# Cross-attention: value products and sums of all heads in one run, operands restacked by batch, projections moved half a round earlier

## The chip, the cores and the metric

The kernel runs on one core of a Trainium2 chip. The metric is the device time of one execution in microseconds (us). Engines: PE is TensorE, DVE is VectorE, ACT is ScalarE, POOL is GpSimd; SP only issues transfers.

## What is computed

Three layers, each added to its input and followed by a layer norm, over 32 sequences of 128 tokens of 128 values: a state-space layer (SSD), cross-attention to `ctx_1024`, and a layer of 8 experts of which each token uses 2. The change is in the second layer and in its joints with the other two. Cut to what matters:

```python
xq, xk, xv = (proj(q, wq), proj(k, wk), proj(v, wv))      # 16 heads of 8
scores = jnp.einsum('bhqd,bhkd->bhqk', xq, xk) / math.sqrt(HD)
scores = jnp.where(causal[None, None], scores, -jnp.inf)
probs = jax.nn.softmax(scores.astype(jnp.float32), axis=-1).astype(xq.dtype)
out = jnp.einsum('bhqk,bhkd->bhqd', probs, xv)
return jnp.einsum('bsd,ed->bse', out.transpose(0, 2, 1, 3).reshape(bsz, seqlen, DM), wo)
...
x = _layernorm(x + _L0_attn_ref(x, ...))
x = _layernorm(x + _L0_xattn_ref(x, ctx_1024, ctx_1024, ...))
x = _layernorm(x + _L0_ffn_ref(x, ...))
```

## The kernel before

The program has one hand-written list of instructions for each engine; the lists meet only at semaphores, so the order within an engine is what the code says. The 32 sequences go in 16 pairs. `pairs` runs the SSD stage, one `body` a pair. `rounds_of_pairs` runs attention: in round n, `half(n, p, turn, j, has)` is called for j = 0 and 1, one batch of 128 tokens each, p being the parity of n. `has(k)` says whether pair n + k exists: a round works on several pairs at once, from the projections of pair n + 2 to the routing of pair n − 2.

For a batch, PE first forms the scores of four groups of four heads (`scores`, L810 to L826: a mask matmul L821 and one matmul a head L824); DVE takes each group's maxima (`reduce_max`, L1399), writes them as bf16 parts (`split_max`), PE transposes these (`turn_max`, L831), DVE copies them back (`copy_nmT`). Half a round later PE forms the scores again, transposed and with the negative maximum added (`scores_T`, L844 to L849), ACT takes the exponentials (`exps`, L1141), and PE multiplies them by the values (`values`, L859), in strips of 32 columns of the array for four heads at a time. v carries a column of ones, so its strips hold the sums of the exponentials too; `copy_att` (L1147) copies the strips to memory, `sums` (L871) spreads the sums over the columns by one matmul, `invert` takes 1/sum as Ln and Exp, `normalise` (L1423) multiplies and `out_proj` (L877) applies wo in four matmuls; `residual` (L1428), layer norm and routing follow (`copy_row` L1161, `turn_x2` L887, `logits`, `counts`, `route_*`, and `scatter` L627 of the rows to `slots` in DRAM by POOL).

The scores are matmuls in bf16 with q and k each in three bf16 parts, nine products stacked over 72 rows (`stack`). To get there, `front_tr` (L698) transposes x and context of a pair, `front_qk` (L705) and `front_v` (L710) project, `split_qk` (L1360 to L1364) makes the parts, and SP's `restack` (L431 to L446) writes them to a scratch in DRAM (five transfers) and loads the stacks from it (six). The loads wait for `t_ps`, the transposed scores of the pair that last used this stack. SP's own order is, in each round, `load_a` (L421; x and context of pair n + 2) and then `restack` of pair n + 2. `front_tr` and `front_qk` of pair n + 2 stand in half j = 1 on PE; the very first, of pair 0, stand in the last body of the SSD stage.

At the joint to the experts, `pad_experts` (L330) writes 128 rows of padding behind each expert's last row, on SP and on ACT, from places counted on the chip. `turn_experts` (L1201) meanwhile turns the experts' weights. The last stage loads the two parts of each token (`load_y`), adds, normalises (L1234 on ACT) and stores the result from SP.

## Time and profile before

| what | us |
|---|---|
| median of 3 runs (885.2, 887.69, 889.18) | 887.69 |
| the profiled execution, its own time | 886.96 |
| span of that profile | 885.2 |
| PE busy in it | 734.6 (83%) |
| mean granted PE clock | 0.927 of full |

The span is from the first to the last record. All other times in this document that belong to the kernel before are places in that span or durations in it.

### The profile page before, as it was taken

What the parts mean: (1) busy time and instruction counts of PE and PEld (TensorE: products, weight loads), DVE (VectorE), ACT (ScalarE), POOL (GpSimd) and SP (SyncE); (2) the same over time, 40 slices, a digit from 0 to 9 for tenths busy, and PEclk for the clock granted to TensorE, in tenths of its full rate; (3) what the DMA queues carried; (4) which work ended last, traced back from release to release, by engine and by line L of the source; (5) the groups of instructions that cost most, each with busy time, mean ns of one, the idle gap of its engine ahead of it and who ended that gap; (6) DMA issues with size and microseconds to landing.
All of it is one profiled execution on the core that took longest, in us unless ns stands there. A gap on an engine that the chain in (4) does not pass through costs nothing.

```text
span 885.2 us, 20564 instructions
## 1 busy us (share of the span) xinstructions
PE 734.6 (83%) x6238; PEld 591.1 (67%) x6302; DVE 499.4 (56%) x1730; ACT 399.2 (45%) x957; POOL 295.0 (33%) x468
## 2 busy tenths in 40 slices
PE   5999998973878789898888888976599999999950
PEld 5988888872555566666665666545488888888840
DVE  4666676672445566666566666647444444444536
ACT  2444444440334444444444454544455555555525
POOL 8455665650000212222121222235033333333433
PEclk9999999995799999999999999997799999999985
DMA  5000000006444444444444444306411111111128
GB/s 173 3 15 12 0 0 0 0 25 149 82 75 90 102 102 99 103 85 90 88 89 91 90 102 97 67 22 202 110 46 42 45 44 42 42 45 44 39 84 223
DMA packets 101896, 63.29 MB, mean 71 GB/s; under 512 B 8280, under 2 KB 98400, under 8 KB 101856
## 3 DMA queue, kind: packets, MB, share of 16 engines
q1 hardware_dynamic: 96928, 53.53, 26.7%
q0 software_dynamic: 4352, 8.99, 3.5%
q8 instruction: 22, 0.36, 0.2%
q10 hardware_dynamic: 576, 0.27, 0.2%
q14 instruction: 18, 0.15, 0.1%
HBM read 40.06 MB, written 20.53 MB: 68 GB/s over the span
## 4 chain that ended last, share of the span: by engine, by line
PE 54%; DMA 17%; SPq 10%; DVE 10%; issue 5%; ACT 2%; DVEq 0%; POOL 0%; ACTq 0%; POOLq 0%
PE bank L1003 12%; DMA a_in<-in_ctx_dram 11%; PE bank L1019 7%; SPq L446 5%; PE bank L1010 4%; PE bank L739 3%; PE bank L720 3%; PE bank L705 3%; PE bank L824 2%; PE bank L859 2%; SPq L428 2%; DMA stack<-scr 2%; PE bank L877 2%; PE bank L848 2%; PE bank L844 2%
## 5 line engine op out<-in xcount | busy, mean ns | idle before, releaser
L1399 DVE TENSOR_REDUCE mx<-bank 128x4 f32<-128x512 f32 x128 | 87.4, 690 | 127.4 <-PE bank L824 125.7
L326 POOL TENSOR_TENSOR spare_pool<-minus_half 1x1 f32<-1x1 f32 x88 | 16.1, 183 | 294.2 <-DVE slot_i L1474 170.3
L1003 PE MATMUL bank<-w_all,xeh 128*128 x288 | 109.1, 420 | 0.0
L1141 ACT ACTIVATE pT<-bank 128x512 f32<-128x512 f32 x128 | 74.8, 598 | 64.9 <-PE bank L849 64.9
L649 POOL DMA_INDIRECT parts<-y_out,part_i x72 | 70.8, 983 | 31.8 <-issue 30.4
L848 PE MATMUL bank<-stack 72*128 72x128 bf16 x512 | 77.9, 229 | 1.7 <-issue 0.5
L849 PE MATMUL bank<-nm_T,sel_max 128*128 128x128 bf16 x512 | 77.9, 229 | 0.0
L1019 PE MATMUL bank<-w_all,hT 128*128 x576 | 76.3, 275 | 0.9 <-DVE y_out L1571 0.9
L1019 PEld LDWEIGHTS bank<-w_all,hT 128*128 128x128 f32 x576 | 70.0, 192 | 1.3 <-issue 1.3
L627 POOL DMA_INDIRECT slots<-row,slot_i x64 | 64.5, 1007 | 19.0 <-issue 18.7
L824 PE MATMUL bank<-stack 72*128 72x128 bf16 x512 | 53.4, 230 | 16.9 <-DMA stack<-scr 11.9
L1564 DVE TENSOR_TENSOR hid<-sg,bank 128x512 f32<-128x512 f32 x72 | 49.5, 688 | 29.4 <-ACT sg L1220 26.5
L849 PEld LDWEIGHTS bank<-nm_T,sel_max 128*128 128x128 bf16 x512 | 52.8, 103 | 17.2 <-issue 3.3
L1003 PEld LDWEIGHTS bank<-w_all,xeh 128*128 128x128 f32 x288 | 54.8, 190 | 11.0 <-issue 0.5
L1225 ACT ACTIVATE hT<-bank 128x512 f32<-128x512 f32 x72 | 43.0, 597 | 41.4 <-PE bank L1010 41.4
L824 PEld LDWEIGHTS bank<-stack 72*128 72x128 bf16 x512 | 42.8, 104 | 21.6 <-issue 7.2
L1003 PE MATMUL bank<-w_all,xel 128*128 x144 | 56.9, 395 | 0.0
L859 PE MATMUL bank<-pT,v_pad 128*32 128x128 f32 x1024 | 55.0, 287 | 0.0
L603 POOL TENSOR_TENSOR v_eps<-mv,eps_pool 128x2 f32<-128x2 f32 x32 | 6.3, 198 | 142.5 <-DVE mv L1340 142.5
L848 PEld LDWEIGHTS bank<-stack 72*128 72x128 bf16 x512 | 52.4, 102 | 0.0
L1010 PE MATMUL bank<-ident,hid 128*128 128x128 f32 x288 | 44.0, 275 | 8.2 <-issue 8.2
L1010 PEld LDWEIGHTS bank<-ident,hid 128*128 128x128 f32 x288 | 34.3, 140 | 22.5 <-issue 15.4
(261 smaller groups left out, 1899.5 us busy)
## 6 DMA issues: line engine op xcount, KB each, us to landing
stack<-scr SPq DMA_DIRECT2D x96, 192.0 KB
scr<-qk_part SPq DMA_DIRECT2D x48, 128.0 KB, 2.4
xs_in<-slots SPq DMA_DIRECT2D x72, 65.0 KB, 1.8
y_in<-parts SPq DMA_DIRECT2D x16, 256.0 KB, 5.0
x_nat<-in_x_dram SPq DMA_DIRECT2D x8, 256.0 KB, 5.5
a_in<-x_nat SPq DMA_DIRECT2D x16, 128.0 KB, 7.1
a_in<-in_ctx_dram SPq DMA_DIRECT2D x16, 128.0 KB, 6.5
scr<-qk_part SPq DMA_DIRECT2D x32, 64.0 KB, 2.1
```

Of the source, the lines that this page charges most:

```text
L627: nc.gpsimd.indirect_dma_start(out=slots, out_offset=bass.IndirectOffsetOnAxis(ap=slot_i[p][:, 2 * j + k:2 * j + k + 1], axis=0), in_=row[ ...
L649: nc.gpsimd.indirect_dma_start(out=parts, out_offset=bass.IndirectOffsetOnAxis(ap=part_i[q][:, 0:1], axis=0), in_=y_out[q][:, :], in_offse ...
L824: last = pe.matmul(b[:, q * P:(q + 1) * P], stack[p][0][:, h, j * S:(j + 1) * S], stack[p][1][:, h, j * S:(j + 1) * S], start=False, stop= ...
L848: pe.matmul(o, stack[p][1][:, h, j * S:(j + 1) * S], stack[p][0][:, h, j * S:(j + 1) * S], start=False, stop=False)
L849: last = pe.matmul(o, sel_max[:, h, :], nm_T[j][:, :], start=False, stop=(q == HG - 1))
L859: last = pe.matmul(bank[6][32 * q:32 * q + 32, g * P:(g + 1) * P], v_pad[p][j][:, HG * g + q, :], pT[j][:, g, q * P:(q + 1) * P], start=Tr ...
L1003: last = pe.matmul(b[:, :], xx[q][:, :], mine[:, w + part, :], start=(z_ == 0), stop=(z_ == 2))
L1010: last = pe.transpose(bank[3][:, c * P:(c + 1) * P], hid[q % 2][:, c * P:(c + 1) * P], ident[:, :])
L1019: last = pe.matmul(bank[4][:, 0:D], hT[q % 2][:, c * P:(c + 1) * P], mine[:, 0, c * P:(c + 1) * P], start=(c == 0), stop=(c == FC - 1))
L1141: nc.scalar.activation(pT[j][:, g, :], bank[4 + g % 2][:, :], ACT.Exp, scale=HD ** -0.5).then_inc(p_r, 1)
L1399: nc.vector.tensor_reduce(mx[j][:, HG * g:HG * g + HG], bank[2 + g % 2][:, :].rearrange("p (h k) -> p h k", h=HG), AX_X, ALU.max).then_inc ...
L1564: nc.vector.tensor_tensor(hid[q % 2][:, :], sg[q % 2][:, :], bank[2][:, :], ALU.mult).then_inc(m_hid, 1)
```

## The change

- Values and sums of all four groups are one run of 32 strip matmuls (16 with `v_pad`, 16 with `ones_pad`), behind all exponentials of a batch. They give the sums already spread over the columns, so `copy_att` and `sums` go, inversion and division run over 128 columns, not 512, and `out_proj` is one matmul with the plain wo. Its padded copy (16 transfers by SP) goes; the columns of wq and wk are permuted.
- The scratch has rows of 256 bytes, `spread` writes it in five transfers, and `restack` loads one batch's half of the stacks in six transfers with rows of 4 KB. It waits only for the transposed scores of that batch. SP's list is now: spread, restack of batch 0, `load_a` of the pair after the next, restack of batch 1.
- `front_tr` and `front_qk` move from half j = 1 to the end of half j = 0, `front_v` to j = 1 for the next pair. Pairs 0 and 1 are projected in the last two bodies of the SSD stage.
- On DVE `split_qk`, the layer norm's statistics and its normalisation stand between the reduces of half j = 1, and `route_top` between those of j = 0. `turn_x2` stands behind the first score group of half j = 0. The maxima have two parts, not three, and their transpose has another bank.
- All rows of `slots` are filled with padding by SP at the start (nine transfers of 18.1 MB in all), and `pad_experts` goes.
- In the last stage each partition takes four neighbouring tokens (2 KB in one piece, before 512 B), eight buffers take turns instead of four, and ACT issues the stores.

The diff, cut:

```diff
-        sel_sum = sb("sel_sum", [P, P])
+        ones_pad = sb("ones_pad", [P, HG * VW])
...
-        qk_part = [sb(f"qk_part{p}", [P, NPART, 2, 2 * S], BF16) for p in range(2)]
+        qk_part = [sb(f"qk_part{p}", [P, 2, 2, NPART, S], BF16) for p in range(2)]
         qk_rest = sb("qk_rest", [P, 2, 2 * S])
-        v_pad = [[sb(f"v_pad{p}{j}", [P, HEADS, 32]) for j in range(2)] for p in range(2)]
+        v_pad = [[sb(f"v_pad{p}{j}", [P, HG, HG * VW]) for j in range(2)] for p in range(2)]
...
-        att = [sb(f"att{j}", [P, HG * P]) for j in range(2)]
-        inv = [sb(f"inv{j}", [P, HG * P]) for j in range(2)]
-        scr = [nc.dram_tensor(f"scr{p}", (HEADS, 5, HD, 2, 2 * S), BF16, kind="Internal").ap() for p in range(2)]
+        att = [sb(f"att{j}", [P, P]) for j in range(2)]
+        inv = [sb(f"inv{j}", [P, P]) for j in range(2)]
+        scr = [nc.dram_tensor(f"scr{p}", (2, 2 * 5, HD * HEADS, S), BF16, kind="Internal").ap() for p in range(2)]
...
-            sp.wait_ge(s_wTr, 4)
-            sp.wait_ge(s_pool, POOLN)
-            for h in range(HEADS):
-                g, q = divmod(h, HG)
-                sp.dma_start(wo_pad[32 * q:32 * q + HD, g, :], wx_T["wo"][HD * h:HD * h + HD, :]).then_inc(s_wop, 16)
+            sp.wait_ge(c3, C2N)
+            for e in range(NE):
+                sp.dma_start(slots[e * CAP:(e + 1) * CAP, :].rearrange("(b p) w -> p b w", p=P),
+                             pad_rows[:, e:e + 1, :].to_broadcast([P, CAP // P, WIDE])).then_inc(pad_w, 16)
+            sp.dma_start(slots[PAD_ROW:PAD_ROW + NE * P, :].rearrange("(b p) w -> p b w", p=P), pad_rows[:, NE:2 * NE, :]).then_inc(pad_w, 16)
...
-                    sp.wait_ge(ln_d, n + 1)
-                else:
-                    sp.wait_ge(ln_d, NPAIR)
+                if isinstance(n, int):
+                    sp.wait_ge(ln_d, min(n + 1, NPAIR))
+                if not isinstance(n, int) or n >= 2:
...
+            def spread(n, p, k):
...
                 sp.wait_ge(q_st, 3 * n + 3)
                 w = scr[p]
-                for i in range(NPART):
-                    sp.dma_start(w[:, i, :, :, :].rearrange("h d a s -> h d (a s)"),
...
-                                 qk_part[p][:, i, :, :].rearrange("q a s -> q (a s)")).then_inc(scr_w[p], 16)
-                for i in range(2):
-                    sp.dma_start(w[:, NPART + i, :, 1, :], qk_part[p][:, i, 1, :]).then_inc(scr_w[p], 16)
+                sp.dma_start(w[0, 0:2 * NPART, :, :].rearrange("i r s -> r i s"),
+                             qk_part[p][:, 0, :, :, :].rearrange("r j i s -> r (j i) s")).then_inc(scr_w[p], 16)
+                for j in range(2):
+                    for slot, parts_ in ((0, NPART), (NPART, 2)):
+                        sp.dma_start(w[1, 5 * j + slot:5 * j + slot + parts_, :, :].rearrange("i r s -> r i s"),
+                                     qk_part[p][:, 1, j, 0:parts_, :]).then_inc(scr_w[p], 16)
                 sp.wait_ge(scr_w[p], k * 80 + 80)
+            def restack(n, p, j):
                 if not isinstance(n, int) or n >= 2:
-                    sp.wait_ge(t_ps, 8 * n - 8)
+                    sp.wait_ge(t_ps, 8 * n - 12 + 4 * j)
                 for s_ in range(NPART):
-                    for a, first in ((0, 0), (1, s_)):
-                        sp.dma_start(stack[p][a][24 * s_:24 * s_ + 24, :, :],
-                                     w[:, first:first + NPART, :, a, :].rearrange("h i d s -> (i d) h s")).then_inc(st_ld[p], 16)
+                    for a, first in ((0, NPART * j), (1, 5 * j + s_)):
+                        sp.dma_start(stack[p][a][24 * s_:24 * s_ + 24, j, :, :],
+                                     scr[p][a, first:first + NPART, :, :].rearrange("i (d h) s -> (i d) h s", h=HEADS)).then_inc(st_ld[p][j], 16)
             load_a(0, 0)
             load_a(1, 1)
-            restack(0, 0, 0)
-            def half(n, p, turn, j, has):
-                if j == 0 and has(0) and has(2):
+            def through_dram(n, p, k):
+                spread(n, p, k)
+                restack(n, p, 0)
+                if not isinstance(n, int) or n + 2 < NPAIR:
                     load_a(n + 2, p)
-                if j == 1 and has(2):
-                    restack(*pair_at(n, p, turn, 2))
+                restack(n, p, 1)
+            through_dram(0, 0, 0)
...
+            with sp.Fori(1, NPAIR // 2 - 1) as i:
+                through_dram(i * 2, 0, i)
+                through_dram(i * 2 + 1, 1, i)
+            through_dram(NPAIR - 2, 0, NPAIR // 2 - 1)
+            through_dram(NPAIR - 1, 1, NPAIR // 2 - 1)
...
+                sp.wait_ge(sc_d[k], 16 * 4 * NPAIR // 2)
...
@@ -495,21 +496,16 @@
             for q in range(DEPTH):
                 sp.wait_ge(p_sc[q], 16 * NTILE // DEPTH)
...
             def load_y(g):
-                wait(sp, f_c, g - NQ + 1)
                 for k in range(TOPK):
-                    sp.dma_start(y_in[g % NQ][:, k, :, :], by_token[:, k, g * 4:g * 4 + 4, :]).then_inc(f_ld[g % NQ], 16)
+                    sp.dma_start(y_in[g % NQ][:, k, :, :], by_token[:, k, g, :, :]).then_inc(f_ld[g % NQ], 16)
...
-            for g in range(NG):
-                sp.wait_ge(f_n, g + 1)
-                sp.dma_start(out_rows[:, g * 4:g * 4 + 4, :], f_o[g % NQ][:, :, :]).then_inc(f_w[g % NQ], 16)
-            for q in range(NQ):
-                sp.wait_ge(f_w[q], 16 * NG // NQ)
+            sp.wait_ge(f_w, 16 * NG)
...
+                pe.transpose(bank[6][:, 2 * P:2 * P + P // 2].bitcast(BF16), nm_part[j][:, :, :].rearrange("p i h -> p (i h)"),
...
-            def values(n, p, j, g):
+            def values(n, p, j):
                 m = n * 2 + j
-                pe.wait_ge(p_r, m * 4 + g + 1)
-                if g == 0:
-                    pe.wait_ge(v_r, n + 1)
-                    wait(pe, att_r, m)
+                pe.wait_ge(p_r, m * 4 + 4)
+                pe.wait_ge(v_r, n + 1)
+                wait(pe, an_r, m)
                 for q in range(HG):
-                    last = pe.matmul(bank[6][32 * q:32 * q + 32, g * P:(g + 1) * P], v_pad[p][j][:, HG * g + q, :],
-                                     pT[j][:, g, q * P:(q + 1) * P], start=True, stop=True)
-                if g == HG - 1:
-                    last.then_inc(pv_ps, 1)
-            def sums(n, j):
-                m = n * 2 + j
-                pe.wait_ge(att_r, m + 1)
-                wait(pe, ln_x, (m + NPAIR * 2))
-                if j == 0:
-                    wait(pe, rt, (n - 2) * RT + 10 if not isinstance(n, int) or n >= 2 else 0)
-                pe.matmul(bank[7][:, :], sel_sum[:, :], att[j][:, :], start=True, stop=True).then_inc(z2_ps, 1)
+                    for g in range(HG):
+                        pe.matmul(bank[6][32 * g:32 * g + 32, 0:P], v_pad[p][j][:, g, 32 * q:32 * q + 32],
+                                  pT[j][:, g, q * P:(q + 1) * P], start=(q == 0), stop=(q == HG - 1))
+                for q in range(HG):
+                    for g in range(HG):
+                        last = pe.matmul(bank[6][32 * g:32 * g + 32, P:2 * P], ones_pad[:, 32 * q:32 * q + 32],
+                                         pT[j][:, g, q * P:(q + 1) * P], start=(q == 0), stop=(q == HG - 1))
+                last.then_inc(pv_ps, 1)
             def out_proj(n, j):
                 m = n * 2 + j
                 pe.wait_ge(an_r, m + 1)
-                for g in range(HG):
-                    last = pe.matmul(bank[7][:, 0:D], att[j][:, g * P:(g + 1) * P], wo_pad[:, g, :], start=(g == 0), stop=(g == HG - 1))
-                last.then_inc(o2_ps, 1)
+                wait(pe, ln_x, (m + NPAIR * 2))
...
+                pe.matmul(bank[7][:, 0:D], att[j][:, :], wx_T["wo"][:, :], start=True, stop=True).then_inc(o2_ps, 1)
...
-                def V_(g):
-                    if cur:
-                        values(n, p, j, g)
+                fronts = j == 0 and has(2) and has(0)
+                S_(0)
+                if j == 0 and has(-2):
+                    turn_x2(n - 2, p)
                 T_(0)
-                if j == 1 and has(2):
-                    front_tr(*pair_at(n, p, turn, 2))
-                S_(0)
+                S_(1)
                 if j == 1 and has(-2):
                     counts(n - 2, p)
-                T_(1)
-                if j == 1 and has(2):
-                    front_qk(n + 2, p)
-                S_(1)
-                if bef:
-                    sums(bn, bj)
-                if j == 0 and has(-2):
-                    turn_x2(n - 2, p)
-                V_(0)
-                S_(2)
                 if j == 0 and has(-2):
                     logits(n - 2, p)
+                T_(1)
+                if j == 1 and has(1) and has(-1):
+                    front_v(n + 1, 1 - p)
+                S_(2)
+                if bef:
+                    values(bn, (1 - p) if j == 0 else p, bj)
+                S_(3)
+                if fronts:
+                    front_tr(*pair_at(n, p, turn, 2))
                 T_(2)
-                V_(1)
-                if j == 1 and has(2):
-                    front_v(n + 2, p)
-                S_(3)
                 T_(3)
-                V_(2)
+                if fronts:
+                    front_qk(n + 2, p)
                 if bef:
                     out_proj(bn, bj)
                 if nxt:
                     turn_max(np_, nj)
-                V_(3)
...
                 act.wait_ge(pv_ps, m + 1)
-                wait(act, o2_ps, m - 1)
-                nc.scalar.activation(att[j][:, :], bank[6][:, :], ACT.Copy).then_inc(att_r, 1)
-            def invert(n, j):
-                m = n * 2 + j
-                act.wait_ge(z2_ps, m + 1)
-                nc.scalar.activation(inv[j][:, :], bank[7][:, :], ACT.Ln).then_inc(lnz, 1)
+                wait(act, an_r, m - 1)
...
                 last.then_inc(f_n, 1)
+                act.wait_ge(f_n, g + 1)
+                act.dma_start(out_rows[:, g, :, :], f_o[q][:, :, :]).then_inc(f_w, 16)
...
                     reduce_max(np_, nj, 0)
+                if j == 1 and has(-1):
+                    ln_stats(n - 1, 1 - p, NPAIR)
                 if j == 1 and has(-2):
                     route_count(n - 2, p)
+                if j == 1 and has(2) and has(0):
+                    split_qk(n + 2, p)
                 if nxt:
                     reduce_max(np_, nj, 1)
-                if j == 1 and has(2):
-                    split_qk(n + 2, p)
+                if j == 0 and has(-2):
+                    route_top(n - 2, p)
                 if nxt:
                     reduce_max(np_, nj, 2)
+                if j == 1 and has(-1):
+                    ln_norm(n - 1, 1 - p, NPAIR)
+                if nxt:
+                    reduce_max(np_, nj, 3)
                 if bef:
                     normalise(bn, bj)
                 if nxt:
-                    reduce_max(np_, nj, 3)
                     split_max(np_, nj)
                     copy_nmT(np_, nj)
-                if j == 1 and has(-1):
-                    ln_norm(n - 1, 1 - p, NPAIR)
                 if bef:
                     residual(bn, bp, bj)
                 if j == 1 and has(-2):
                     route_rows(*pair_at(n, p, turn, -2))
                 if j == 0 and has(-2):
-                    route_top(n - 2, p)
                     route_hot(n - 2, p)
-                if j == 0 and has(-1):
-                    ln_stats(n - 1, 1 - p, NPAIR)
```

On PE, the middle of half j = 0 in the steady loop. In these lists an ISA or REGISTER_ALU row only waits or counts, and "waits" names semaphores. The strips of one group stand between score groups (before):

```order
L824 MATMUL bank<-stack 128x128 x4
L866 ISA
L318 REGISTER_ALU [waits att_r]
L871 MATMUL bank<-att,sel_sum 128x512 [waits ln_x]
L318 REGISTER_ALU [waits row_copied]
L887 MATMUL bank<-ident,row 128x128 [waits v_r]
L887 MATMUL bank<-ident,row 128x128
L854 REGISTER_ALU
L856 REGISTER_ALU [waits p_r]
L859 MATMUL bank<-pT,v_pad 32x128 [waits att_r,v_r]
L859 MATMUL bank<-pT,v_pad 32x128 x3
L817 REGISTER_ALU
```

After, the same half with its third and fourth score group:

```order
L823 MATMUL bank<-mask_q,ident_bf 128x512 [waits red]
L826 MATMUL bank<-stack 128x128 x4
L855 ISA
L860 MATMUL bank<-pT,v_pad 32x128 [waits an_r,v_r,p_r]
L860 MATMUL bank<-pT,v_pad 32x128 x15
L864 MATMUL bank<-pT,ones_pad 32x128 x16
L322 REGISTER_ALU
L823 MATMUL bank<-mask_q,ident_bf 128x512 [waits red]
L826 MATMUL bank<-stack 128x128 x4
L689 ISA
L322 ISA [waits v_r,a_loaded0]
```

The sums matmul L871 and its wait for `att_r` are gone; sixteen value strips and sixteen strips of ones follow each other, and `front_tr` (L696 after) stands behind the last score group of this half. `turn_x2` has left this place.

On SP, one round of the loop, before:

```order
L429 ISA
L429 DMA a_in<-in_ctx_dram 128x2x128
L434 ISA
L437 DMA scr<-qk_part 16x8x512 [waits q_split]
L437 DMA scr<-qk_part 16x8x512 x2
L440 DMA scr<-qk_part 16x8x256 x2
L441 ISA
L443 ISA [waits scratch_written0]
L446 DMA stack<-scr 24x16x256 [waits t_ps]
L446 DMA stack<-scr 24x16x256 x5
```

After, one pair of the loop:

```order
L430 DMA scr<-qk_part 128x6x128 [waits q_split]
L434 DMA scr<-qk_part 128x3x128
L434 DMA scr<-qk_part 128x2x128
L434 DMA scr<-qk_part 128x3x128
L434 DMA scr<-qk_part 128x2x128
L436 ISA
L441 ISA [waits scratch_written0]
L444 DMA stack<-scr 24x2048 [waits t_ps]
L444 DMA stack<-scr 24x2048 x5
L421 REGISTER_ALU
L422 ISA [waits tr_ps]
L422 DMA a_in<-x_nat 128x256
```

The load of `a_in` follows the first six stack loads, which wait for one batch, and is followed by six more.

On DVE, half j = 1, before:

```order
L1340 BN_AGGR mv<-stats 128x2 x2
L1398 ISA
L1399 TENSOR_REDUCE mx<-bank 128x4 [waits s_ps0]
L1460 TENSOR_TENSOR pos<-bank,base 128x16 [waits r_cnt]
L1436 REGISTER_ALU
L1462 TENSOR_TENSOR base<-bank,base 128x8 [waits rt_chain]
L1436 REGISTER_ALU
L1399 TENSOR_REDUCE mx<-bank 128x4 [waits s_ps1,rt_chain]
L1358 REGISTER_ALU
L1360 TENSOR_TENSOR qk_rest<-bank,qk_part 128x512 [waits qa_r]
```

After:

```order
L1399 ISA [waits rt_chain]
L1400 TENSOR_REDUCE mx<-bank 128x4 [waits s_ps0]
L1333 ISA
L1334 BN_STATS stats<-xr 128x6 [waits ln_x]
L1333 REGISTER_ALU
L1334 BN_STATS stats<-xr 128x6 [waits ln_x]
L332 MEMSET spare_dve 1x1 [waits ln_s]
L1337 BN_AGGR mv<-stats 128x2 x2
L1460 TENSOR_TENSOR pos<-bank,base 128x16 [waits r_cnt]
L1436 REGISTER_ALU
L1462 TENSOR_TENSOR base<-bank,base 128x8 [waits rt_chain]
L1436 REGISTER_ALU
```

Between the first reduce (the row ahead of these) and the second now stand the layer norm's statistics, the counts and the split, of which the last row is the beginning.

## Rows read from the trace of the kernel before

**Rows 1.** Windows of the span: start:end, us, busy by engine (PE, PEld, DVE, ACT, POOL), clock, DMA, GB/s

```profile
0.00:190.00 190.00, 167.60 (x1285) 160.04 (x1287) 120.49 (x357) 84.04 (x226) 113.45 (x192) 1.00 0.08 24
190.00:218.24 28.24, 10.18 (x60) 8.06 (x61) 12.93 (x39) 4.99 (x11) 5.43 (x9) 0.68 0.55 122
218.24:581.50 363.26, 315.33 (x3309) 218.80 (x3369) 214.61 (x764) 160.25 (x353) 67.89 (x93) 0.92 0.43 90
...
377.38:382.05 4.67, 4.45 (x31) 3.68 (x33) 0.94 (x3) 1.24 (x3) 0.43 (x1) 0.63 0.00 0
```

**Rows 2.** PE's `turn_max`: busy, first to last start

```profile
L831 PE MATMUL bank<-ident_bf,nm_part x32: 219/219/287, 218.2 to 581.5; 128*128 128x128 bf16 x32
```

**Rows 3.** The chain that ended last, a round of attention: start, us, what

```profile
370.80 6.44 DMA a_in<-in_ctx_dram
...
377.38 0.93 PE bank L698 x4
...
380.57 1.21 PE bank L705 x4
...
382.22 0.91 PE bank L871 x2
383.13 0.36 PE bank L859 x8
...
385.07 0.64 PE bank L710 x4
...
387.20 1.09 PE bank L877 x8
```

**Rows 4.** Waits: us, times, longest

```profile
PE bank L698 <- DMA a_in<-in_ctx_dram: 38.8, 14, 4.7
```

**Rows 5.** Timeline of SP's queue: start, us

```profile
384.83 1.86 SPq L437 DMA_DIRECT2D scr<-qk_part  x3
386.73 1.25 SPq L440 DMA_DIRECT2D scr<-qk_part  x2
389.55 3.13 SPq L446 DMA_DIRECT2D stack<-scr  x6
```

**Rows 6.** Timeline of PE, in brackets the idle time before and its releaser

```profile
388.12 0.22 PE L831 MATMUL bank<-ident_bf,nm_part 128*128 128x128 bf16 x1
...
397.13 0.22 PE L831 MATMUL bank<-ident_bf,nm_part 128*128 128x128 bf16 x1
...
210.33 0.63 PE L824 MATMUL bank<-stack 72*128 72x128 bf16 x4 [11.90 <-DMA stack<-scr]
...
626.74 0.66 PE L966 MATMUL bank<-ident,w_nat 128*128 128x128 f32 x2 [5.04 <-DVE w_all L1516]
```

**Rows 7.** Timeline of DVE

```profile
188.31 0.60 DVE L1353 TENSOR_SCALAR x_nat<-xr,mv,r_ln 128x128 f32<-128x128 f32 x2
...
193.97 0.69 DVE L1364 TENSOR_TENSOR qk_part<-qk_rest,qk_part 128x512 bf16<-128x512 f32 x1
...
595.99 0.29 DVE L1428 TENSOR_TENSOR xr<-x_nat,bank 128x128 f32<-128x128 f32 x1 [1.25 <-PE bank L877]
```

**Rows 8.** DMA issues: times, size, median us to landing

```profile
scr<-qk_part SPq DMA_DIRECT2D x48, 128.0 KB, 2.4
...
slots<-pad_rows SPq DMA_DIRECT2D x1, 520.0 KB, 6.5
```

**Rows 9.** Timeline of ACT

```profile
389.40 0.42 ACT L1161 ACTIVATE row<-x_nat 128x256 f32 x1 [1.82 <-DVE x_nat L1353]
...
625.20 1.09 ACT L1201 ACTIVATE w_all<-bank 128x512 fp32r<-128x512 f32 x2 [8.19 <-issue]
```

**Rows 10.** Costliest groups: busy, mean ns, idle before

```profile
L1399 DVE TENSOR_REDUCE mx<-bank 128x4 f32<-128x512 f32 x128 | 87.4, 690 | 127.4 <-PE bank L824 125.7
```

**Rows 11.** DMA queues: packets, MB, share of 16 engines

```profile
q1 hardware_dynamic: 96928, 53.53, 26.7%
```

**Rows 12.** Timeline of POOL

```profile
34.17 2.04 POOL L579 TENSOR_TENSOR ua<-upto,dt_parts 128x512 fp32r<-128x512 f32 x2 [6.80 <-DVE dt_parts L1297]
```

More of the change, by code:

```diff
@@ L471, in _ @@
                     load_w(k, e)
-            rounds_of_pairs(sp, half)
-            for i in range(1, 4):
-                last_half(half, i)
+            with sp.Fori(1, NPAIR // 2 - 1) as i:
[3 more added lines that the diff above has]
+            through_dram(NPAIR - 1, 1, NPAIR // 2 - 1)
             hand_over(sp)
@@ L802, in body @@
                 yy(n, p, 1)
+                if nxt and not nxt2:
+                    front_tr(0, 0, 0)
                 oo(n, p, 0)
@@ L805, in body @@
                     front_x(n + 1, 1 - p, 1)
+                if nxt and not nxt2:
+                    front_qk(0, 0)
+                    front_v(0, 0)
                 oo(n, p, 1)
@@ L823, in scores @@
                     h = HG * g + q
-                    last = pe.matmul(b[:, q * P:(q + 1) * P], stack[p][0][:, h, j * S:(j + 1) * S], stack[p][1][:, h, j * S:(j + 1) * S],
+                    last = pe.matmul(b[:, q * P:(q + 1) * P], stack[p][0][:, j, h, :], stack[p][1][:, j, h, :],
                                      start=False, stop=(q == HG - 1))
@@ L1121, in body @@
                 sq_step(n, 1)
+                if nxt and not nxt2:
+                    copy_aT(0, 0)
                 if nxt2:
@@ L1126, in body, with copy_v @@
                     xdt_step(n + 1, 1 - p, 1)
+                if nxt and not nxt2:
+                    first_part(0, 0, 0)
+                    copy_v(0, 0)
+                if not nxt:
+                    copy_v(1, 1)
+            def copy_v(n, p):
+                act.wait_ge(v_ps, n + 1)
+                if isinstance(n, int) and n == 0:
+                    act.wait_ge(s_pool, POOLN)
+                for j in range(2):
+                    last = nc.scalar.activation(v_pad[p][j][:, :, :].rearrange("p g (q c) -> p g q c", c=VW)[:, :, :, 0:HD],
+                                                bank[0][:, j * P:(j + 1) * P].rearrange("p (g q d) -> p g q d", g=HG, d=HD), ACT.Copy)
+                last.then_inc(v_r, 1)
             pairs(act, body)
             nc.scalar.preload_act_table_set("natural_log_exp_and_others")
-            def copy_v(n, p):
-                act.wait_ge(v_ps, n + 1)
-                for j in range(2):
-                    last = nc.scalar.activation(v_pad[p][j][:, :, 0:HD],
-                                                bank[0][:, j * P:(j + 1) * P].rearrange("p (h d) -> p h d", d=HD), ACT.Copy)
-                last.then_inc(v_r, 1)
             def exps(n, j, g):
@@ L1182, in half @@
                     nc.scalar.activation(x2T[p][:, :], bank[0][:, 0:2 * S], ACT.Copy).then_inc(r_T, 1)
+                if cur:
+                    exps(n, j, 0)
+                    exps(n, j, 1)
+                if j == 1 and has(1) and has(-1):
+                    copy_v(n + 1, 1 - p)
                 if bef:
                     invert(bn, bj)
+                if j == 0 and has(2) and has(0):
+                    copy_aT(n + 2, p)
                 if cur:
@@ L1390, in body @@
                     ln_norm(n - 1, 1 - p, 0)
+                if nxt and not nxt2:
+                    split_qk(0, 0)
                 o_step(n, p, 1)
@@ L1503, in half @@
                 if j == 0 and has(-2):
-                    route_top(n - 2, p)
                     route_hot(n - 2, p)
-                if j == 0 and has(-1):
-                    ln_stats(n - 1, 1 - p, NPAIR)
             dve.wait_ge(c3, C2N)
```

168 lines of the change are left out of this document (76 added, 92 removed).

## The prediction, made before the changed kernel ran

> **What bounds the kernel now.** I read the span by stages first [rows 1]: the SSD stage fills 190 us, a start of attention 28.24, its steady rounds 363.26, the hand-over to the experts, the experts' tiles, which the change leaves alone, and the tail follow. TensorE (PE) is busy for 315.33 of the 363.26, at a granted clock of 0.92. So what can move is the start, the rounds, the hand-over and the tail.
>
> The rounds: one transpose of the maxima (`turn_max`, L831) marks each half. 32 of them, the first at 218.2, the last at 581.5 [rows 2], make 31 halves in 363.3 us: 11.72 each, 23.44 a round. The chain of waits shows which wait ends last [rows 3]: `front_tr`, four transposes of `a_in`, begins at 377.38, when the transfer of the context rows has landed; that transfer began at 370.80. The waits say the same of all rounds: 38.8 us of PE stand before L698 for it [rows 4], 2.7 in each of 14. On SP's queue [rows 5] five writes to scratch take 1.86 + 1.25 to issue, six stack loads 3.13 behind them, and `load_a` stands behind these in the program. The stack loads wait until the transposed scores of the pair are done, so `a_in` is asked for late in the half that needs it. The stall is paid twice: in the 4.67 us behind it PE runs at 0.63 [rows 1], not far above the lower of its two levels, 1.2 of 2.4 GHz. A half without that stall, from turn_max at 388.12 to the next at 397.13 [rows 6], takes 9.01.
>
> **Start of attention.** Now `split_qk(0)` ends at 194.66 (193.97 + 0.69) [rows 7], five writes and six loads follow, PE stands 11.90 us for the last of them until 210.33 [rows 6], and another 7.91 go until the first turn_max at 218.24, with projections of pair 1 in between. After: pair 0 is split one body earlier, behind the normalisation that ends there at 188.91 (188.31 + 0.60) [rows 7]. Its three operations take about 2.0, and the added projections lengthen that body by a microsecond or so; I put the split's end at 192.2. From there the writes take 3.1 to issue and 2.4 to land [rows 8], six loads of half the size 3.1 to issue and some 2.5 to land: about 203. Four score groups with no projection between them, the split and the transposition: 4.5 (7.91 less 3.4, an estimate for L705 and L710 from their 1.85 in the rounds [rows 3], doubled nearly for the low clock). First turn_max at 207.5: **−10.5**; bounds −4 (the writes land 2.5 later, all loads as slow as now, less the earlier split) to −14 (no lengthening).
>
> **Rounds.** PE's own need of a round: (363.26 − 38.8 − 29)/15.5 = 19.1, where 29 is the 8% that the clock took. The pieces, two halves of 9.01 plus 0.93 (L698), 1.21 (L705) and 0.64 (L710) [rows 3], make 20.8 with a part of it at the low clock. I take 19.7, between the two. What the change does to each half, with durations from the chain [rows 3]: the sums matmul goes (−0.91, L871 at 382.22); out_proj is one matmul for four (1.09 → 0.27: −0.82); value strips were four times 0.36 and are now 32 matmuls, eight times: +1.44. Of the price of four strips no row shows another order of issue; below it is bounded by one full-width f32 matmul, 1.09/4 = 0.27, above by no overlap, about 1.1 for four; I take 0.36, the same instruction. So −0.29 a half, −0.6 a round: 19.1.
>
> The `a_in` wait: `load_a(n+2)` now stands ahead of the second restack, whose loads are the ones that wait for scores; it waits for `front_tr(n)` and two completions long done, and its data are used a round later. I cost it at nothing; its cover is more than 15 us. Two things are late next. `turn_x2` now stands right behind S_(0) at the top of half j=0 and waits for `copy_row` on ScalarE, whose four steps begin with 0.42 at 389.40 behind the normalised `x_nat` [rows 9]: about 0.75 a round. And VectorE: in half j=1 four reduces of 0.69 [rows 10], three split operations of 0.69 [rows 7], the layer-norm statistics (0.95) and normalisation (0.60, 188.31) and the counts, the division and the split of the maxima (1.2) make 7.6 that go ahead of turn_max, plus 1.5 to 3 carried in from the half before: 9.1 to 10.6 against PE's 9.6 in that half. I put 0.35 on it. Round 19.1 + 1.1 = 20.2, half 10.1; 31 × (11.72 − 10.1) = **−50**. The bounds: strips at 0.27 and no new wait give 9.2 (−78); strips at 1.1 would give 13 (+40), but the row of 0.36 for the same shape is nearest and I leave that end to the rivals. The rows that copy, invert and normalise (512 to 128 wide) get off ACT and VectorE and are worth nothing by themselves while PE sets the half.
>
> **Scratch writes at 256 bytes.** 2,048 packets a pair for 640. Queue q1 took 26.7% of 16 engines' span for 96,928 packets [rows 11], 0.267 × 16 × 885.2/96,928: 39 ns each, so 5.0 us of 16 engines instead of 1.6, beside a DMA share of 0.43. From the end of the split to the loaded stack: 3.1 issue + 2.4 to 5 + 3.1 + 3 = 11.6 to 14.2. The split ends 5.3 into half j=1 and its stack is wanted in S_(0) of the next round's half j=1, a round of 20.2 on: latency hides up to 14.7. I cost it at nothing, with 0.5 to 3 us of slack. **Rule against the change.** The Trainium skill's page "DMA: Bandwidth & Descriptors", section "Specifications", gives 512 B as the least transfer for line rate, below it the engine does a read-modify-write. No run here shows a 256 B row to scratch; were each such row dearer by that, the time would be that of rival (d).
>
> **Cold start** after the shorter start: +1. **Drain.** From the last turn_max at 581.5 to the last residual at 595.99 [rows 7] and its layer norm lie 17.3 us; four value runs, copies and sums in a row become one, with a 128-wide inversion: **−5** (−2 to −8).
>
> **Hand-over.** Four of the pad transfers are issued by ACT, which is idle 8.19 around them before its next copy at 625.20 [rows 9]; behind it PE is idle 5.04 before the next transposes at 626.74 [rows 6]. All of it goes: **−7** (−3 to −10). It is replaced by 18.1 MB written at the start: 34,816 rows of 520 B, by 39 ns and 16 engines 85 us, queued behind weights from some 27 us on, done near 110 us. POOL fills the rows for it among its constants, ahead of the 6.80 in which it waits for VectorE before its first product L579 [rows 12]. Its cover is the SSD stage with a DMA share of 0.08. Bound: 34 blocks at the 6.5 us that 520 KB took in the kernel before [rows 8], one after the other, 221 us; then load_a(0) behind them on the same queue is late by 60.
>
> **Tail.** 512 B runs become 2 KB, buffers no longer wait; but ACT issues eight stores (about 0.4 to 0.6 each, as a write to scratch takes of its queue, 1.86/3 [rows 5]) between its copies, where SP issued them beside it: **−1** (−4 to +2).
>
> Sum: −10.5 − 50 + 1 − 5 − 7 − 1 = −72.5. The profiled execution took 886.96 (span 885.2), the median of the runs 887.69, 0.73 above. 886.96 − 72.5 = 814.5, **815** by the median.
>
> **The rivals.**
> (a) *The forecast*, its own range 803 to 828: 0.50.
> (b) *Strips cheaper in one run.* 32 strips follow each other, where now runs of four stand between full-width score groups. If a change of shape costs PE something, it is now paid once a half, not four times: strips at 0.27 instead of 0.36, −0.72 a half. In half j=1 VectorE takes over, so only half of it counts: 16 × 0.72 = 11.5 less, 803. For it: in the chain the first strips after full-width work have no gap of their own that I could see, so it speaks weakly. 0.15. The Trainium skill's "TensorEngine Tiling (Array Packing)", section "Key Properties", says that changing the tiling mode drains the engine; that would lie on this side.
> (c) *A VectorE or latency chain takes the place of the wait.* Reduce, split, transpose, copy, scores, exps, values, inversion, division, projection are one loop; if reduces fall behind by 1 us a half, as 10.5 + 0.7 of VectorE in j=1 and the waits in j=0 allow, halves are 11.2: −16 instead of −50, 849. VectorE is busy 214.61 of 363.26, which speaks against. 0.20.
> (d) *Slower: the scratch loop becomes the bound.* Place: writes of 256 B between split and stack load. Price: the round is 20.2 for a latency up to 14.7 and grows one for one beyond; with 23.5 of gain outside the rounds (10.5 + 5 + 7 + 1), less 1, the kernel is slower than before from a round of 23.44 + 22.5/15.5 = 24.9, a latency of 19.4. If the 256 B packets cost three times the 39 ns and are not shared out well (the q write lands 12 instead of 2.4), latency is 22, round 27.5: 887 + 15.5 × 4.1 − 22.5 = 928. For: no row shows such rows; against: the traffic is light. 0.05 on that side, 0.05 between (830 to 892).
> (e) *Pads delay the start*, by the bound above: +60, 875. For it the size, against it the low share at that time. 0.05.
>
> **The numbers.** Likeliest 815. The range for 8 in 10 goes from 793 (b with a start at its better bound) to 858 (c and a part of d). 0.5%, 4.4 us, is about the least that a measurement of this kernel tells from no change: faster 0.93 (a, b, c, e and 0.03 of d's milder half), same 0.02 (the rest of that half), slower 0.05 (d).
>
> **What will show it.** Right: no wait before front_tr, turn_max every 10.1, a granted clock near 1.0 in the rounds, the first turn_max at about 207, pads done by 110, no 5 us gap in PE before the experts. Each step is wrong by itself: strips dearer than 0.36; waits of PE on VectorE's maxima or of S_(0) on the stack (c, d); `load_a(0)` later than the SSD stage's end (e). The forecast fails as a whole if halves stay above 11.

## The result and the profile after

The changed kernel takes 767.4 us (median of 4 runs, 766.92 to 767.93); the kernel before took 887.52 beside it. The ratio is 0.8648 (95% interval 0.8628 to 0.8669): 120 us faster. The forecast was 815, the range 793 to 858. The direction was right and the size was not; the time lies below the range.

The windows of the changed kernel, cut at the first and the last `turn_max`, answer to [rows 1] (columns as there), and the row of L834 to [rows 2]:

```profile
190.00:204.90 14.90, 6.75 (x46) 5.08 (x45) 11.44 (x35) 3.04 (x6) 5.84 (x10) 0.83 0.72 168
204.90:471.30 266.40, 250.14 (x4003) 207.27 (x4064) 190.06 (x744) 130.58 (x323) 66.13 (x93) 0.99 0.50 127
```

```profile
L834 PE MATMUL bank<-ident_bf,nm_part x32: 219/227/288, 204.9 to 471.3; 128*128 128x128 bf16 x32
```

The rounds take 266.4 us, not 363.26: 8.59 a half, 17.2 a round. PE is now busy for 94% of them at a granted clock of 0.99. What it still waits for in the rounds is little (waits of PE; us in all, times, longest):

```profile
PE bank L826 <- DVE mx L1400: 4.2, 10, 0.6
PE bank L884 <- ACT row L1163: 3.9, 9, 0.8
PE bank L826 <- issue: 3.2, 20, 0.2
```

For the joints, three rows of PE and one of SP of the kernel before that were not shown: the last rows' transposes by `turn_x2`, the first transposes of an expert's rows, and the first load of the last stage.

```profile
602.92 0.69 PE L887 MATMUL bank<-ident,row 128*128 128x128 f32 x2 [0.94 <-ACT row L1162]
...
632.37 0.31 PE L977 MATMUL bank<-ident,xs_in 128*128 128x128 f32 x1 [2.84 <-DMA xs_in<-slots]
...
856.78 12.79 SPq L504 DMA_DIRECT2D y_in<-parts  x16
```

The same places after:

```profile
489.76 0.69 PE L884 MATMUL bank<-ident,row 128*128 128x128 f32 x2 [1.13 <-ACT row L1163]
...
512.26 0.30 PE L968 MATMUL bank<-ident,xs_in 128*128 128x128 f32 x1 [0.48 <-DMA xs_in<-slots]
...
737.76 8.11 SPq L504 DMA_DIRECT2D y_in<-parts  x16
```

Each stage is a difference of such places, and together they are the 119.6 us between the spans (885.2 and 765.6):

| stage | forecast | measured |
|---|---|---|
| up to the first turn_max (218.2, 204.9) | −10.5 | −13.3 |
| rounds (363.3, 266.4), with the cold start | −49 | −96.9 |
| last turn_max to last turn_x2 (21.4, 18.5) | −5 | −3.0 |
| from there to the first expert tile (29.5, 22.5) | −7 | −7.0 |
| experts (224.4, 225.5) | 0 | +1.1 |
| last stage (28.4, 27.8) | −1 | −0.6 |

So nearly all of the miss lies in the rounds: a round of 17.2 where 20.2 was forecast. The start's 2.8 more and the drain's 2.0 less nearly cancel.

### The profile page after: what moved, and what is told of

Its sections match the earlier page's. It is cut to its first block, busy times and chain, and to the rows that moved or that the text cites. A ratio compares the mean times of both kernels' runs of the same rounds, so it can differ in the third digit from the quotient of the medians.

```text
span 765.6 us, 22082 instructions
## 1 busy us (share of the span) xinstructions
PE 666.7 (87%) x7006; PEld 579.1 (76%) x7070; DVE 469.3 (61%) x1697; ACT 368.6 (48%) x925; POOL 289.7 (38%) x456
## 4 chain that ended last, share of the span: by engine, by line
PE 67%; DVE 13%; issue 8%; ACT 5%; DMA 3%; SPq 1%; DVEq 1%; ACTq 0%; POOL 0%; POOLq 0%
PE bank L994 13%; PE bank L1010 8%; PE bank L1001 5%; PE bank L848 3%; PE bank L741 3%; PE bank L722 3%; PE bank L849 3%; PE bank L826 3%; PE bank L860 3%; PE bank L844 2%; PE bank L864 2%; DVE xr L1343 2%; PE bank L778 2%; ACT f_o L1229 2%; DVE stats L1334 2%
## 5 line engine op out<-in xcount | busy, mean ns | idle before, releaser
L1147 ACT ACTIVATE pT<-bank 128x512 f32<-128x512 f32 x128 | 76.4, 597 | 70.6 <-PE bank L849 66.6
L848 PE MATMUL bank<-stack 72*128 72x128 bf16 x512 | 73.7, 221 | 2.2 <-issue 0.2
L849 PE MATMUL bank<-nm_T,sel_max 128*128 128x128 bf16 x512 | 73.6, 221 | 0.0
L625 POOL DMA_INDIRECT slots<-row,slot_i x64 | 62.7, 979 | 19.5 <-issue 19.2
L849 PEld LDWEIGHTS bank<-nm_T,sel_max 128*128 128x128 bf16 x512 | 50.6, 99 | 15.6 <-issue 0.6
L826 PE MATMUL bank<-stack 72*128 72x128 bf16 x512 | 50.8, 222 | 9.8 <-DVE mx L1400 4.2
L826 PEld LDWEIGHTS bank<-stack 72*128 72x128 bf16 x512 | 40.4, 99 | 16.2 <-issue 1.4
L1001 PEld LDWEIGHTS bank<-ident,hid 128*128 128x128 f32 x288 | 34.3, 140 | 22.5 <-issue 15.4
L848 PEld LDWEIGHTS bank<-stack 72*128 72x128 bf16 x512 | 50.4, 98 | 0.3
L1209 ACT ACTIVATE xeh<-bank 128x128 fp32r<-128x128 f32 x72 | 20.0, 277 | 60.3 <-DVE y_out L1572 58.8
## 6 DMA issues: line engine op xcount, KB each, us to landing
slots<-pad_rows SPq DMA_DIRECT2D x8, 2145.0 KB, 31.9
```

The costliest lines, as they stand in the source:

```text
L625: nc.gpsimd.indirect_dma_start(out=slots, out_offset=bass.IndirectOffsetOnAxis(ap=slot_i[p][:, 2 * j + k:2 * j + k + 1], axis=0), in_=row[ ...
L826: last = pe.matmul(b[:, q * P:(q + 1) * P], stack[p][0][:, j, h, :], stack[p][1][:, j, h, :], start=False, stop=(q == HG - 1))
L848: pe.matmul(o, stack[p][1][:, j, h, :], stack[p][0][:, j, h, :], start=False, stop=False)
L849: last = pe.matmul(o, sel_max[:, h, :], nm_T[j][:, :], start=False, stop=(q == HG - 1))
L1001: last = pe.transpose(bank[3][:, c * P:(c + 1) * P], hid[q % 2][:, c * P:(c + 1) * P], ident[:, :])
L1147: nc.scalar.activation(pT[j][:, g, :], bank[4 + g % 2][:, :], ACT.Exp, scale=HD ** -0.5).then_inc(p_r, 1)
```

## The experiments

Differences in us are medians against the 767.4 of the changed kernel, which ran beside the kernel before only for the result above. The experiments ran at other times, with medians of the kernel before from 885.55 to 886.95, so a difference of 2 or 3 us is not told from none. Line numbers are those of each run's own kernel.

### Where the wait for `a_in` led

The forecast began from the wait of `front_tr` for `a_in`. One edit of the kernel before (run e1) takes that wait away:

```diff
                 sp.wait_ge(scr_w[p], k * 80 + 80)
+                if not isinstance(n, int) or 1 <= n < NPAIR - 1:
+                    load_a(n + 1, 1 - p)
                 if not isinstance(n, int) or n >= 2:
                     sp.wait_ge(t_ps, 8 * n - 8)
...
-                if j == 0 and has(0) and has(2):
-                    load_a(n + 2, p)
...
```

> The kernel before with one thing of the change: SP issues load_a of the next pair between the scratch writes and the stack loads that wait for scores. Theory: the wait before front_tr (38.8 us in all) and the low clock behind it go and nothing takes their place: a round falls from 23.44 to about 20.0 (two halves of 9.01 and projections of 2.0 at the high clock), 15.5 x 3.4 = -53, 835 us, and the rounds end at about 20.0, not at the 17.2 of the changed kernel, because PE's own work is unchanged. Rival 1: the wait was nearly all of it: the round comes close to 17.5 and the time to 795. Rival 2: another latency takes the place of the wait: less than -25.

Measured: 881.89, ratio 0.996 (0.9927 to 0.9994). Rival 2 was right. The waits of PE in the rounds, and pieces of the chain through one of them:

```profile
PE bank L830 <- DMA stack<-scr: 35.3, 13, 3.8
```

```profile
376.02 0.39 PE bank L830 x4
...
380.15 0.69 DVE qk_rest L1366
...
381.33 0.70 DVE qk_part L1370
...
384.58 2.06 DMA scr<-qk_part
...
386.66 0.07 SPq L428
...
387.50 0.45 SPq L429
...
390.77 7.89 DMA stack<-scr
...
399.01 0.39 PE bank L830 x4
```

The 38.8 us before `front_tr` [rows 4] became 35.3 before the scores, which now wait for their stack. The chain shows why. The scores of a pair start at 376.02; behind them on PE come the projections of the next pair; their split ends at 382.03 (381.33 + 0.70), and its stack is there at 399.01. That is a loop: o = 6.0 from the scores' start to the split's end and L = 17.0 from there through scratch make 22.99, 0.45 below the 23.44 that the `a_in` wait showed; the rounds take 357.4/15.5 = 23.06 on average. A chain of waits names only the longer of two loops. But 1.3 us of this L (386.66 to 387.95, L428 and L429) are the issue of `load_a`, which the edit itself puts between the writes and the stack loads. So the loop that lay hidden in the kernel before was nearer 21.7 (an estimate, 22.99 less 1.3), and the edit lengthened it as it took the wait away. No run has the one without the other.

### What cut the loop

Three runs put back one piece of the change each, and two put back a pair of them. First (e5) the place of the projections, half a round later as before (on PE, with the copies and the split behind them):

```diff
-                fronts = j == 0 and has(2) and has(0)
+                fronts = j == 1 and has(2) and has(0)
                 S_(0)
+                if fronts:
+                    front_tr(*pair_at(n, p, turn, 2))
...
                     front_v(n + 1, 1 - p)
+                if fronts:
+                    front_qk(n + 2, p)
```

> The changed kernel with front_tr, front_qk, their copies and the split back in the second half of half j = 1 (after S_(0) and T_(1)), half a round later; all else as changed. Theory, from the run with the earlier a_in: a round cannot be shorter than L + o, L from the end of the split to the stack in memory, o from the start of half j = 1 to the end of the split. Before: L = 17.0, o = 6.0, 23.0. Changed: L = 9.7 (2.6 + 1.4 + 2.4 + 3.3), o = 4.9, below PE's 17.2. Here o = 7: 16.7, still just below, so 767 to 775, and the place of the projections alone is worth little. Rival: the place is what broke the loop, and the round goes back towards 21 to 23: 830 to 860.

Measured: 770.41, +3, as the theory had it (rounds of 269.8/15.5 = 17.4). Then (e6) the rows of scratch, 512 bytes apart so that a load reads 256 bytes at a time (the three reads and writes of `scr` take `0:S` of a row):

```diff
-        scr = [nc.dram_tensor(f"scr{p}", (2, 2 * 5, HD * HEADS, S), BF16, kind="Internal").ap() for p in range(2)]
+        scr = [nc.dram_tensor(f"scr{p}", (2, 2 * 5, HD * HEADS, 2 * S), BF16, kind="Internal").ap() for p in range(2)]
...
```

> The changed kernel with scratch rows 512 bytes apart, so that each stack load reads pieces of 256 bytes (384 a load, as many as before) in place of 4 KB; the same bytes. Theory (round = L + o where that is over 17.2): the last load then lands some 8 us after its issue as in the kernel before, L about 15, o = 4.9, a round of about 20: +40, 807 (797 to 815). Rival: the path through scratch has slack at any row size and only PE's work counts: within 5 of 767.

Measured: 780.56, +13 and not +40. The loads land sooner than assumed. The long waits for stacks stand at the start of attention (4.63, 1.39 and 7.88 us at 201.68, 208.14 and 240.12, where the changed kernel has 2.23 and 0.58); behind them the rounds have only two more, 1.5 us in all. L was put too high, at the 15 of a whole pair's bytes. Both edits together (e7):

> Both: late projections and loads in pieces of 256 bytes. Theory: L about 15, o about 7, a round of 22: +75, 842 (825 to 860), more than the sum of the two alone, since each uses up the slack of the other. Rival (only PE's work counts): within 10 of 767.

Measured: 803.38, +36, more than 3 + 13, so they share slack, and less than the +75 forecast. Two rows of PE, one round apart:

```profile
320.79 0.60 PE L823 MATMUL bank<-mask_q,ident_bf 128*128 128x512 bf16 x1 [2.14 <-DMA stack<-scr]
...
341.03 0.39 PE L823 MATMUL bank<-mask_q,ident_bf 128*128 128x512 bf16 x1 [1.09 <-DMA stack<-scr]
```

The split in between (its last step starts at 328.43 and takes 0.69) ends at 329.12: o = 8.3, L = 11.9, 20.2 for this round; not every round is held (300.3/15.5 = 19.4 on average). This o went into the next two expectations. The third piece (e9) is the refill by batch: the first scores wait for both batches' stacks again.

```diff
                     pe.wait_ge(st_ld[p][j], k * 96 + 96)
+                    if j == 0:
+                        pe.wait_ge(st_ld[p][1], k * 96 + 96)
```

> The changed kernel, but the first scores of a pair wait for the stacks of both its batches, as before, not for those of the first. Theory (round = L + o where that is over PE's 17.2): the second batch's loads are issued behind load_a and land some 5 us later, so L grows from about 10 to 14.5; o is 4.9: 19.4 a round, 15 x 2.2 = +33, 800. Rival: six loads of 4 KB rows land so soon that both batches are there in time: within 5 of 767.

Measured: 798.55, +31, with rounds of 290.1/15.5 = 18.7 in the profiled execution, the fastest of four (793.40). And with the late projections (e10):

> The same, and the projections half a round later as in the run e5. Theory: o is 8.3, as in the run with both late projections and small rows, L 14.5: a round of 22.8, close to the 23.06 of the kernel before with its early a_in, 15 x 5.6 = +84, 851: what held the kernel before was the whole pair's stacks behind late projections. Rival: +33 of e9 and +3 of e5 simply add, 803.

Measured: 860.98 (ratio to before 0.9722, 0.9686 to 0.9758), +94, where 31 and 3 add to 34. One round of it, PE and the last step of the split on DVE:

```profile
331.44 0.61 PE L825 MATMUL bank<-mask_q,ident_bf 128*128 128x512 bf16 x1 [4.84 <-DMA stack<-scr]
...
354.39 0.39 PE L825 MATMUL bank<-mask_q,ident_bf 128*128 128x512 bf16 x1 [3.39 <-DMA stack<-scr]
```

```profile
339.49 0.69 DVE L1365 TENSOR_TENSOR qk_part<-qk_rest,qk_part 128x512 bf16<-128x512 f32 x1
```

o = 340.18 − 331.44 = 8.7 and L = 354.39 − 340.18 = 14.2: 22.95, and 353.2/15.5 = 22.8 on average (profiled execution 854.76). As in e1, `load_a` stands ahead of the loads that are awaited, here those of the second batch. The window of these rounds has PE's clock at 0.87, where the kernel before had 0.92 and the changed kernel has 0.99:

```profile
207.30:560.50 353.20, 279.36 (x4003) 227.91 (x4064) 192.22 (x744) 130.49 (x323) 66.28 (x93) 0.87 0.37 94
```

So all the arithmetic of the new attention, with only the whole pair's stacks awaited behind late projections, is back near the round of the kernel before (23.4). The refill by batch is nearly enough by itself (+3 with late projections), the earlier projections by themselves leave +31, and without both the loop is the bound; of the 96.9 us that the rounds gained, 86.8 are lost again (353.2 − 266.4).

### What PE pays for strips

The run of strips was broken seven times in half of the halves (e2), and as a control the same seven matmuls, with the same wait for a free bank, were put ahead of it (e3).

```diff
+                def full():
+                    if j == 1:
+                        pe.matmul(bank[1][:, 0:8], ident_bf[:, :], ones_rows[:, 0:8], start=True, stop=True)
...
                                   pT[j][:, g, q * P:(q + 1) * P], start=(q == 0), stop=(q == HG - 1))
+                    full()
```

> The changed kernel; in half of the halves (16) the run of 32 strips is broken seven times by a full-width matmul of 8 columns into a free bank. Theory: four strips between full-width matmuls cost some 0.13 us more than four strips inside a run (0.36 against about 0.23), so 16 x 7 x (0.13 + 0.03 for the matmul itself) = +18 us, 785. Rival: the break itself costs nothing and the strips are cheaper for another reason (fewer places, an earlier pT): the same as the run with the seven matmuls ahead, about +3.

> The control to the run that is broken: the same seven full-width matmuls in the same 16 halves, all ahead of the 32 strips, which stay one run. Theory: seven matmuls of 8 columns cost about 0.2 us together: +3 us at most, 770. Rival (the matmuls and their wait cost, not the breaks): as much as the broken run.

Measured: 794.01 broken and 768.69 ahead; the same work, 25.3 us apart, 0.226 a break (16 × 7). The timeline of PE shows both kinds of run in the broken kernel (f32 strips have two records each):

```profile
328.79 1.08 PE L867 MATMUL bank<-pT,v_pad 128*32 128x128 f32 x32
329.69 1.06 PE L872 MATMUL bank<-pT,ones_pad 128*32 128x128 f32 x32
...
337.53 0.43 PE L867 MATMUL bank<-pT,v_pad 128*32 128x128 f32 x8
337.88 0.18 PE L863 MATMUL bank<-ones_bf,ident_bf 128*128 128x8 bf16 x1
337.99 0.43 PE L867 MATMUL bank<-pT,v_pad 128*32 128x128 f32 x8
```

In one run sixteen strips take 0.90 (328.79 to 329.69), 0.225 for four. Broken, four and the small matmul repeat every 0.46. The kernel before paid 0.36 for four between full-width matmuls [rows 3], and its trace had a sign of the edge: strips begin 0.15 behind the last full-width matmul, where these follow each other at 0.06.

```profile
384.44 0.22 PE L848 MATMUL bank<-stack 72*128 72x128 bf16 x1
384.50 0.22 PE L849 MATMUL bank<-nm_T,sel_max 128*128 128x128 bf16 x1
384.65 0.42 PE L859 MATMUL bank<-pT,v_pad 128*32 128x128 f32 x8
385.00 0.71 PE L710 MATMUL bank<-wv_T,a_T 128*128 128x128 f32 x4
```

The strips are f32 and the scores bf16. That change alone shows no such gap, as a full-width f32 matmul of the changed kernel begins 0.06 behind a bf16 one:

```profile
332.52 0.22 PE L849 MATMUL bank<-nm_T,sel_max 128*128 128x128 bf16 x1
332.58 0.65 PE L705 MATMUL bank<-a_T,wq_T 128*128 128x256 f32 x2
```

What in the change of width takes the time, the runs do not show.

One more run (e4) asks whether PE's work still sets the half: the sixteen strips of ones a second time, with the same result.

```diff
-                for q in range(HG):
+                for again in range(2):
+                    for q in range(HG):
```

> The changed kernel with the 16 ones strips issued twice, the second time over the first. Theory: PE sets the half, every microsecond on it is paid: 32 x 0.95 = +30 us, 797. Rival: VectorE or the loop of scores, maxima, exponentials and values sets the half in part and PE has slack: under +15.

Measured: 793.38, +26 for 32 × 0.9 = 29 of PE's work. PE sets the half, with a tenth of the added work absorbed.

### The joints, and a faster version

The padding put back at the hand-over, and taken from the start (e8):

> The changed kernel with the padding written behind each expert's last row at the hand-over, as before, and none at the start. Theory of the prediction: +7 (3 to 10), all of it between the last round and the first expert tile; the SSD stage as it was. Rival: at the hand-over the weights' loads and turning are on the path, and the pads stand beside them: +2 or less.

Measured: 774.04, +6.6. From the last `turn_x2` to the first expert tile go 29.9 us (490.16 to 520.11) instead of 22.5, as in the kernel before. ACT and PE show the gap of [rows 6, 9] again:

```profile
513.32 3.04 ACT L1204 ACTIVATE w_all<-bank 128x512 fp32r<-128x512 f32 x6 [8.64 <-issue]
```

```profile
514.86 2.80 PE L962 MATMUL bank<-ident,w_nat 128*128 128x128 f32 x12 [5.54 <-DVE w_all L1524]
```

Last, `turn_x2` one step later (e11), and then the last stage's stores issued by SP as well (e12):

```diff
                 S_(0)
-                if j == 0 and has(-2):
-                    turn_x2(n - 2, p)
                 T_(0)
+                if j == 0 and has(-2):
+                    turn_x2(n - 2, p)
                 S_(1)
...
```

> The changed kernel with turn_x2 behind the first transposed scores of half j = 0 (its copy on ACT behind the first exponentials) and logits behind T_(1). Theory: PE's 4 us of waits for copy_row in the rounds go, and nothing waits in their place: -4, 763. Rival: logits come later, VectorE's route_top waits and holds back the third reduce: no change or slower by 3.

Measured: 761.95, ratio 0.8601 (0.8574 to 0.8629): about 5 below the changed kernel, whose interval (0.8628 to 0.8669) it just touches. The rounds take 260.8 us, not 266.4. The wait for `row` is down from 3.9 to 1.3 and the one for `mx` is as it was:

```profile
PE bank L826 <- DVE mx L1401: 4.2, 10, 0.6
...
PE bank L884 <- ACT row L1163: 1.3, 1, 1.3
```

> The same, and the last stage's stores issued by SP. Theory: ScalarE, which sets the pace of the tail at 2.07 us for a group of four rows (1.65 of work and 0.42 of issue and wait), goes on without a pause: 7 x 0.4 = -3 against the run without it, 760. Rival: the tail is held by the stores' landing, whoever issues them: no change against that run.

Measured: 760.97, ratio 0.8594 (0.8568 to 0.8619): not to be told from the run without the stores moved, and below both kernels of this study beyond their intervals. ACT in the last stage of the changed kernel, then ACT and SP here:

```profile
747.00 1.65 ACT L1229 ACTIVATE f_o<-fin,f_b,f_r 128x128 f32<-128x128 f32 x4 [15.03 <-DVE f_b L1601]
748.68 0.38 ACTq L1233 DMA_DIRECT2D out_dram<-f_o  x1
749.12 1.65 ACT L1229 ACTIVATE f_o<-fin,f_b,f_r 128x128 f32<-128x128 f32 x4 [0.47 <-DVE f_b L1601]
...
763.18 0.34 ACTq L1233 DMA_DIRECT2D out_dram<-f_o  x1
```

```profile
741.07 1.65 ACT L1233 ACTIVATE f_o<-fin,f_b,f_r 128x128 f32<-128x128 f32 x4 [15.34 <-DVE f_b L1603]
743.00 1.65 ACT L1233 ACTIVATE f_o<-fin,f_b,f_r 128x128 f32<-128x128 f32 x4 [0.28 <-DVE f_b L1603]
...
742.74 13.06 SPq L510 DMA_DIRECT2D out_dram<-f_o  x8
```

ACT goes at 1.93 a group, not 2.1, and the last store is issued 14.7 us after ACT's first copy instead of 16.5. But from there to the end of the span go 3.9 us (759.7 − 755.8), where it was 2.1 (765.6 − 763.5): all of it is given back.

## Why the prediction was wrong, step by step

- **The price of strips** ("Of the price of four strips no row shows another order of issue ... I take 0.36, the same instruction"): this step failed. Inside a run four take 0.225, below the lower end of 0.27. That end was a share of a chain piece (1.09/4); from start to start the same full-width f32 matmuls take 0.25 (387.13 to 388.12 for four), so four strips together cost about what one of those does. Eight times 0.225 is 1.8, against 1.44 for the four runs before, so +0.36 a half and not +1.44. With the sums (−0.91) and out_proj (−0.82) as put, a half loses 1.37, a round 2.7, where the text had 0.6. This is 2.1 of the 3.0 us by which the round was missed. Rival (b) had the mechanism and its sign, with too small a gain. The bounds of a half, 9.2 and 13, count the changed price in one half of two only; by the text's own terms both halves give 8.8 and 15.5. The Trainium skill's page "TensorEngine Tiling (Array Packing)", section "Key Properties", says that a change of tiling mode drains the engine. The two runs of strips agree with it, at 0.226 us a break, the small matmul included, but show no drain as such.
- **The new waits** (0.75 for `turn_x2`, 0.35 for VectorE): they are 3.9 and 4.2 us in all, 0.25 and 0.27 a round, 0.6 less than put. VectorE did not take over in half j = 1, so rival (b)'s "only half of it counts" and rival (c) fell too.
- **PE's own need** of 19.7 a round was between 19.1 and 20.8. The measured 17.2 with 0.5 of waits and the edits' 2.7 put it near 19.4; that was in order.
- **The `a_in` wait**: that it would vanish was right; that it was the one thing that held the rounds was not. By itself its removal gives 0.4% (the run with the earlier `a_in`). The text reckoned L + o for the changed kernel only; for the kernel before with the earlier `a_in` the same sum gives 23.0, of which that edit itself put in 1.3. The forecast was not harmed, since the change cut that loop too.
- **Scratch at 256 bytes** cost nothing, as put: the five writes land in 2.1 to 2.4 us (medians of the DMA issues), where rows of 512 bytes and 1 KB took 2.1 and 2.4 before, and in the rounds PE waits once, 0.6 us, for a stack, so rival (d) fell. The 512 B that the Trainium skill's "DMA: Bandwidth & Descriptors", section "Specifications", gives as the least transfer for line rate show no price in these writes.
- **Start, hand-over**: −13.3 in its bounds of −4 to −14 (SP begins to write pair 0's parts at 189.38, where the split's end was put at 192.2), −7.0 as put, the latter confirmed by the run with the pads at the joint. The +1 for a cold start is shown by no run apart from the rest; it is in the rounds' −49. **Drain** was put at −5 and gave −3.0. The **pads** at the start lasted to about 129 us (the last is issued from 108.88 and lands 20.1 later), not 110, well ahead of attention; rival (e) fell.

## What to carry to other kernels

A wait that ends a chain hides the loop just below it: add up the next loop (here projections, split, scratch, stack) before a wait is priced, since removing the wait is worth only the distance between the two, and the edit that removes it can lengthen the next. Edits that loosen one loop are not additive, and the pair undone together tells more than each alone. Where instructions use part of the array, look at what they cost inside a run and at its edges; a price that is read from short runs holds the edges.

## What the runs showed of the hardware

Four 32-column f32 strips took 0.225 us in a run. Each full-width matmul of 8 columns put between them added 0.226, itself included; between score groups, in the kernel before, four took 0.36. SP was held for 84.25 us by eight transfers of padding of 2.2 MB each, which it only has to issue and which landed 31.9 us (median) after their issue, as if the transfers ahead had to drain first; that cause was not tried:

```profile
24.59 84.25 SPq L412 DMA_DIRECT2D slots<-pad_rows  x8
108.88 12.39 SPq L414 DMA_DIRECT2D slots<-pad_rows  x1
```

What stood behind them on SP, the first `load_a`, was issued at 121.31 and was not needed for another 60 us (`front_tr` at 182.6).
